# State-space layer and int4 linear layer on eight cores: low-rank product in the warm-up, gate halves between turnings of u\*B, two linear pieces in states 13 and 14, last state scaled by ScalarE

## The chip, the cores and the metric

One Trainium2 chip, all eight cores. Each core computes 512 tokens of one sequence, and no core sends anything to another. The metric is the device time of the slowest core in microseconds (us), lower is better.

## What is computed

```python
xn = layernorm(x)                                   # x: (4, 1024, 256)
# state-space layer, D = 256, STATE = 16
xc = silu(conv4(xn) + conv_b)                       # depthwise, 4 taps, along the tokens
delta = softplus(xc @ Wd.T + bd)
Bm, Cm = xc @ Wb.T, xc @ Wc.T                       # 16 columns each
h[t] = exp(-exp(log_a) * delta[t]) * h[t-1] + delta[t] * xc[t] * Bm[t]    # h: (D, 16)
y[t] = sum over the 16 states of h[t] * Cm[t]
gate = sigmoid(xn @ Wg.T + bg)
attn = (y * gate) @ Wo.T + bo
# linear layer on weights rounded to int4, with a low-rank part
ffn = xn @ quantise_int4(kernel) + bias + (xn @ a) @ b
return x + attn + ffn
```

## The kernel before

A core has two blocks of 512 tokens: PREFIX, the half of the sequence ahead of its own (zeros for an even core), and MAIN, its own. PREFIX only gives the state at which MAIN starts (`h0`). T = 512, a block is held as 4 tiles of 128 tokens, and the 256 channels as two halves h of 128 partitions. The work is written out by hand, one in-order queue per engine, with semaphores between them. Nothing is scheduled by a program.

**Start.** TensorE multiplies 36 times a tile of zeros (`keep_busy`, L870, "warm") while x loads. Then come the transposes of the normalised PREFIX (L744), its convolution (L757, depthwise taps as diagonal matrices), the transposes of MAIN, the low-rank product a·b (L881, from `low_sb`), the projections for delta (L772), B and C (L781, L836), and the turning of u = delta·xc into token layout (L801). ScalarE copies the low-rank product to `ab_sb` (L475); VectorE later adds it to the quantised kernel to give `Wff`, the weights of the linear layer (`quantise_rest`, L664 to L667). VectorE then scales the turned u by B of state 0 (`times_b_first`, L610) and copies `bp_tok`, the B of PREFIX in token layout (L695).

**State loop.** For every state n of 16:
- ScalarE: the exponentials for both blocks (L442, one of 1024 columns per half), three states ahead; a part of u·B in token layout (L461); and, one state behind, the scaling of the turned history by C (`times_c`, L452, four of 256 columns).
- GpSimd: the rest of u·B (L362), and exponentials times u of PREFIX (L351).
- VectorE: `start_state` (L601, one per half): a product with B spread over the partitions, summed to `h0`; then the scan over MAIN (L624, one per half).
- TensorE: `fill_b(n)` (L789, four transposes): spreads B of PREFIX into bank 0, and waits for `h0` of state n-1 since the bank is the only one; `turn_ub(n, h)` (L815, four transposes each) into a ring of three banks; `turn_states` (L847) turns the history back to token layout; `sum_states` (L861) adds it up over the states in banks 6 and 7.

The two halves of the gate product (`project_gate`, L823) also go through banks 6 and 7. ScalarE makes a tanh of each (L468) before banks 6 and 7 may hold the sum.

**Tail.** In state 15 each scan is cut in two parts along the tokens. VectorE scales the last history by C and adds the scaled history of state 14 in one instruction (L714), so that one sum serves both states. TensorE puts the linear layer (L830, `linear`) into the banks of the output, around the last turnings. VectorE forms gate·y (L724), TensorE adds the output product (L929), VectorE adds `xb` = x + biases (L731, `xb` from GpSimd, L382), and three DMAs store.

What sets the order around the change on TensorE is this code:

```python
            for n in range(STATE):
                if n + 1 < STATE:
                    fill_b(n + 1)
                    turn_ub(n + 1, 1)
                if n < HALVES:
                    project_gate(n)
                if 0 < n < STATE - 1:
                    for j in range(PAIRS):
                        sum_states(n - 1, j)
                for j in range(PAIRS):
                    turn_states(n, j)
```

## Time and profile before

| | |
|---|---|
| time, median of 3 runs | 115.49 us (114.88 to 116.15) |
| the profiled execution | 116.2 us |
| its slowest core (core 0), span | 114.7 us |
| the spans of the eight cores | 112.0 to 114.7 us |
| mean granted TensorE clock of the cores | 0.949 (core 0) to 0.970 (core 4) |
| busy: TensorE (PE) | 101.1 us, 88% |
| busy: VectorE (DVE) | 89.2 us, 78% |
| busy: ScalarE (ACT) | 78.4 us, 68% |
| busy: GpSimd (POOL) | 76.4 us, 67% |

The busy shares are means over the whole span. The start, the state loop and the tail have different limits, so the rows further down are read by stretch. PE is TensorE's matmul queue, PEld its weight loads. PEclk is the share of full TensorE speed that was granted.

### The profile page before, as it was taken

How to read it: one execution, taken by the hardware profiler on the slowest of the kernel's cores; microseconds unless marked ns; L12 is line 12 of the kernel's file. 1: busy time of each engine (PE TensorE's matmuls, PEld its weight loads, DVE VectorE, ACT ScalarE, POOL GpSimd, SP SyncE). 2: the span in 40 equal slices, each digit the busy share in tenths (PEclk: the TensorE clock that was granted, in tenths of full speed). 3: DMA queues.
4: the chain of work that ended last, by engine and by line, in shares of the span. 5: the costliest groups of instructions: out<-in, count | busy, mean ns of one | idle time of the engine just before them, and what ended most of it. 6: DMA issues, size and time to landing. Idle time of an engine off the chain costs nothing.

```text
span 114.7 us, 2385 instructions; the slowest of 8 cores (112.0 to 114.7 us)
## 1 busy us (share of the span) xinstructions
PE 101.1 (88%) x612; PEld 75.2 (66%) x612; DVE 89.2 (78%) x168; ACT 78.4 (68%) x133; POOL 76.4 (67%) x101
## 2 busy tenths in 40 slices
PE   3999999999986889969988899889898988999880
PEld 1334546444686775738976788679687976987650
DVE  0458295996985898482999999999999999987450
ACT  0092437159696970999999999999999997550000
POOL 3064316761628699199999999999999999920000
PEclk9999999999995556999999999999999999999997
DMA  1999100000000000000000000000000000000014
GB/s 41 258 261 277 40 0 3 0 0 6 3 0 3 0 0 0 0 0 6 0 3 0 0 6 0 0 3 6 0 0 0 3 6 0 0 0 0 6 57 126
DMA packets 3756, 3.19 MB, mean 28 GB/s; under 512 B 912, under 2 KB 3600, under 8 KB 3744
## 3 DMA queue, kind: packets, MB, share of 16 engines
q1 hardware_dynamic: 2656, 2.23, 6.6%
q10 hardware_dynamic: 1088, 0.81, 2.6%
q8 instruction: 6, 0.10, 0.4%
q14 instruction: 6, 0.05, 0.1%
HBM read 2.51 MB, written 0.52 MB: 27 GB/s over the span
## 4 chain that ended last, share of the span: by engine, by line
PE 62%; issue 13%; ACT 13%; DVE 8%; POOL 0%; DVEq 0%; ACTq 0%; POOLq 0%
PE banks L861 14%; PE banks L847 11%; PE banks L870 10%; ACT hc_tok L452 9%; PE banks L757 6%; PE banks L815 4%; PE banks L789 3%; PE banks L929 3%; PE banks L830 3%; PE banks L823 3%; ACT exps L442 2%; PE banks L772 2%; DVE exps L601 2%; PE banks L744 2%; DVE u L680 1%
## 5 line engine op out<-in xcount | busy, mean ns | idle before, releaser
L351 POOL TENSOR_TENSOR exps<-exps,u 128x1024 f32<-128x1024 f32 (+1 forms) x18 | 38.4, 2137 | 7.3 <-ACT exps L442 7.2
L624 DVE TENSOR_TENSOR_SCAN hist<-exps,h,banks 128x512 f32<-128x512 f32 (+1 forms) x32 | 38.2, 1234 | 0.5 <-DVE exps L601 0.5
L442 ACT ACTIVATE exps<-steps,a_col 128x1024 f32<-128x1024 f32 x32 | 36.7, 1256 | 0.0
L601 DVE SCALAR_TENSOR_TENSOR exps<-exps,prefix_counts_sb,banks 128x512 f32<-128x512 f32 x32 | 22.6, 741 | 6.5 <-PE banks L789 5.7
L452 ACT ACTIVATE hc_tok<-banks,bc_tok 128x256 f32<-128x256 f32 x60 | 25.2, 599 | 2.8 <-PE banks L847 2.8
L861 PE MATMUL banks<-ident_sb,hc_tok 128*128 128x128 f32 x120 | 18.4, 279 | 5.8 <-ACT hc_tok L452 3.8
L362 POOL TENSOR_SCALAR ub_tok<-u_tok,bc_tok 128x256 f32<-128x256 f32 x47 | 22.0, 495 | 0.5 <-ACT u_tok L489 0.5
L815 PE MATMUL banks<-ident_sb,ub_tok 128*128 128x128 f32 x128 | 20.6, 291 | 0.0
L861 PEld LDWEIGHTS banks<-ident_sb,hc_tok 128*128 128x128 f32 x120 | 12.7, 140 | 11.7 <-issue 11.6
L847 PE MATMUL banks<-ident_sb,hist 128*128 128x128 f32 x128 | 17.0, 273 | 0.1
L815 PEld LDWEIGHTS banks<-ident_sb,ub_tok 128*128 128x128 f32 x128 | 16.5, 151 | 0.0
L847 PEld LDWEIGHTS banks<-ident_sb,hist 128*128 128x128 f32 x128 | 14.6, 141 | 1.5 <-issue 1.4
L870 PE MATMUL banks<-warm 128*128 128x512 bf16 x38 | 11.4, 468 | 1.7 <-POOL warm L299 1.7
L789 PE MATMUL banks<-ident_sb,bp_tok 128*128 128x128 f32 x64 | 10.6, 292 | 1.6 <-DVE bp_tok L695 0.9
L870 PEld LDWEIGHTS banks<-warm 128*128 128x128 bf16 x38 | 4.3, 115 | 7.9 <-issue 5.5
L789 PEld LDWEIGHTS banks<-ident_sb,bp_tok 128*128 128x128 f32 x64 | 7.9, 147 | 2.1 <-issue 2.1
L461 ACT ACTIVATE ub_tok<-u_tok,bc_tok 128x256 f32<-128x256 f32 x13 | 8.0, 619 | 0.1
L757 PE MATMUL banks<-xn,taps 128*128 128x512 f32 x16 | 7.4, 597 | 0.2 <-issue 0.2
L772 PE MATMUL banks<-xc,WdT 128*128 128x512 f32 x16 | 7.3, 598 | 0.0
L527 DVE BATCH_NORM_STATS2 stats<-x_tok 128x6 f32<-128x256 f32 x8 | 2.8, 410 | 4.3 <-DMA x_tok<-x 4.3
L772 PEld LDWEIGHTS banks<-xc,WdT 128*128 128x128 f32 x16 | 3.0, 190 | 3.7 <-issue 3.7
L395 ACT ACT_TABLE_LOAD x1 | 1.3, 1283 | 5.8 <-DMA cols_sb<-cols 5.8
(101 smaller groups left out, 105.9 us busy)
## 6 DMA issues: line engine op xcount, KB each, us to landing
x_tok<-x SPq DMA_DIRECT2D x2, 256.0 KB, 4.9
x_tok<-x ACTq DMA_DIRECT2D x2, 256.0 KB, 5.2
WdT<-wd_t SPq DMA_DIRECT2D x1, 256.0 KB, 7.8
kern_sb<-kern ACTq DMA_DIRECT2D x1, 256.0 KB, 9.1
bias_sb<-bias SPq DMA_DIRECT2D x1, 256.0 KB, 7.2
WgT<-wg_t SPq DMA_DIRECT2D x1, 256.0 KB, 7.5
WoT<-wo_t SPq DMA_DIRECT2D x1, 256.0 KB, 7.7
out<-xn_tok SPq DMA_DIRECT2D x1, 256.0 KB, 3.0
```

The costliest lines, as they stand in the source:

```text
L351: nc.gpsimd.tensor_tensor(eu, eu, u[:, PREFIX, halves], ALU.mult).then_inc(eu_ready, halves.stop - halves.start)
L362: ins = nc.gpsimd.tensor_scalar(ub_tok_slot(n)[:, tt], u_tok[:, tt], bc_tok[:, tt, n:n + 1], 0.0, ALU.mult, ALU.add)
L442: nc.scalar.activation(exps[:, n % EXPS, h].rearrange("p c t -> p (c t)"), steps[:, h].rearrange("p c t -> p (c t)"), ACT.Exp, scale=a_col ...
L452: ins = nc.scalar.activation(hc_tok[:, n % 2, tt], hT_ps[:, tt], ACT.Identity, scale=bc_tok[:, tt, STATE + n:STATE + n + 1])
L601: nc.vector.scalar_tensor_tensor(out=eu, in0=eu, scalar=prefix_counts[:], in1=b_ps, op0=ALU.mult, op1=ALU.mult, accum_out=h0[:, n, h:h + 1 ...
L624: nc.vector.tensor_tensor_scan(hist_slot(n)[:, h, tok], decays(n, h)[:, tok], ub_ps(i)[:, tok], start, ALU.mult, ALU.add).then_inc(scanned, 1)
L757: ins = nc.tensor.matmul(conv_ps(c), taps[:, k], conv_tokens(c, h, k), start=(k == 0), stop=(k == TAPS - 1))
L789: ins = nc.tensor.transpose(b_ps[:, tt * P:(tt + 1) * P], bp_tok[:, tt, n:n + 1].broadcast_to([P, P]), ident[:])
L815: ins = nc.tensor.transpose(ub_ps(i)[:, tt * P:(tt + 1) * P], ub_tok_slot(n)[:, tt, h * P:(h + 1) * P], ident[:])
L847: ins = nc.tensor.transpose(hT_ps[:, tt, h * P:(h + 1) * P], hist_slot(n)[:, h, tt * P:(tt + 1) * P], ident[:])
L861: ins = nc.tensor.matmul(y_ps(j)[:, h, t * P:(t + 1) * P], hc_tok[:, n % 2, 2 * j + t, h * P:(h + 1) * P], ident[:], is_transpose=True, st ...
L870: nc.tensor.matmul(banks[:, bank], warm[:, 0:P], warm[:], start=True, stop=True)
```

## The change

- `low` is loaded second on SP's queue, with a semaphore of its own. Its product is made right behind 32 (not 36) warm products, and ScalarE copies it before the first copy of the transposed PREFIX. The warm products go to bank 7.
- `quantise_rest` runs on VectorE behind `times_b_first`. The copy of `bp_tok` moves from VectorE to ScalarE, in front of the copies of u.
- Gate half 0 goes between `turn_ub(0, 1)` and `turn_ub(1, 0)`, and gate half 1 ahead of `turn_states(0)`.
- The linear layer's tiles 0 and 1 are made in bank 0 in the passes n = 13 and n = 14, between B of one state and of the next. ScalarE copies each to `linear_sb`, and GpSimd adds them to `xb`. Tiles 2 and 3 go directly to their output banks.
- The last state's history is scaled by ScalarE, as all others, for each half of the tokens, and each sum of state 14 and 15 is made apart (12 + 4 transposes instead of 8).

The core of the diff:

```diff
-    WARM_UPS = 36
+    WARM_UPS = 32
+    COPIED = 2
+    FIRST_LINEAR = STATE - 1 - COPIED
-        out_tile = lambda tt: banks[:, (3, 3, 0, 1)[tt], (tt == 1) * D:((tt == 1) + 1) * D]
+        out_tile = lambda tt: banks[:, (0, 0, 3, 1)[tt], (tt == 1) * D:((tt == 1) + 1) * D]
+        linear_ps = banks[:, 0, 0:D]
...
             sp.dma_start(x_tok[:, PREFIX, 0:TT // 2], x_tiles[PREFIX][:, 0:TT // 2]).then_inc(x_loaded[PREFIX], 16)
+            sp.dma_start(low[:], low_in.rearrange("r (k d) -> r k d", k=2)).then_inc(low_loaded, 16)
             sp.dma_start(ident[:], ident_in).then_inc(ident_loaded, 16)
...
             nc.gpsimd.tensor_tensor(xb[:], x_tok[:, MAIN], bias[:, 0].unsqueeze(1).broadcast_to([P, TT, D]),
-                                    ALU.add).then_inc(xb_ready, 1)
+                                    ALU.add).then_inc(xb_link, 1)
+            for tt in range(COPIED):
+                pool.wait_ge(linear_copied, tt + 1)
+                pool.wait_ge(xb_link, 1)
+                nc.gpsimd.tensor_tensor(xb[:, tt], xb[:, tt], linear_sb[:, tt], ALU.add).then_inc(xb_ready, 1)
...
             normalise(PREFIX, range(TT - 1, TT))
+            act.wait_ge(ab_done, 1)
+            nc.scalar.copy(ab_sb[:], ab_ps).then_inc(ab_copied, 1)
             act.wait_ge(transposed, 1)
...
             state_exps(0, 1)
+            act.wait_ge(bp_done, 1)
+            nc.scalar.copy(bp_tok[:], bp_tok_ps).then_inc(bp_ready, 1)
...
                     if n + LEAD < STATE:
                         state_exps(n + LEAD, h)
+                if FIRST_LINEAR <= n < FIRST_LINEAR + COPIED:
+                    act.wait_ge(linear_done, n - FIRST_LINEAR + 1)
+                    nc.scalar.copy(linear_sb[:, n - FIRST_LINEAR], linear_ps).then_inc(linear_copied, 1)
+            times_c(STATE - 1, 0)
+            times_c(STATE - 1, 1)
...
             main_u(1)
-            quantise_rest()
             dve.wait_ge(bc_done, 1)
...
             times_b_first()
-            dve.wait_ge(bp_done, 1)
-            nc.vector.tensor_copy(bp_tok[:], bp_tok_ps).then_inc(bp_ready, 1)
+            quantise_rest()
...
             def fill_b(n):
                 if n >= 1:
                     pe.wait_ge(h0_ready, HALVES * n)
+                if n > FIRST_LINEAR:
+                    pe.wait_ge(linear_copied, n - FIRST_LINEAR)
...
             turn_ub(0, 1)
+            project_gate(0)
             turn_ub(1, 0)
-            for n in range(STATE):
-                if n + 1 < STATE:
+            for n in range(STATE - 1):
+                if FIRST_LINEAR <= n:
+                    pe.wait_ge(h0_ready, HALVES * (n + 1))
+                    linear(n - FIRST_LINEAR, linear_ps)
+                    turn_ub(n + 1, 1)
+                    fill_b(n + 1)
+                else:
                     fill_b(n + 1)
                     turn_ub(n + 1, 1)
-                if n < HALVES:
-                    project_gate(n)
-                if 0 < n < STATE - 1:
+                if n == 0:
+                    project_gate(1)
+                if n > 0:
                     for j in range(PAIRS):
                         sum_states(n - 1, j)
                 for j in range(PAIRS):
                     turn_states(n, j)
...
+            pe.wait_ge(scanned, HALVES * (STATE - 1))
+            linear(2, out_tile(2))
+            turn_states(STATE - 1, 0)
+            sum_states(STATE - 2, 0)
+            sum_states(STATE - 2, 1)
+            sum_states(STATE - 1, 0)
+            turn_states(STATE - 1, 1)
+            linear(3, out_tile(3))
             pe.wait_ge(wo_loaded, 16)
+            sum_states(STATE - 1, 1)
```

TensorE, from the first turnings of u\*B to the first turning back of a history. The names: `bp_tok` is `fill_b`, `ub_tok` is `turn_ub`, `WgT` a gate half, `hist` is `turn_states`, `hc_tok` is `sum_states`. Before:

```order
L789 MATMUL banks<-ident_sb,bp_tok 128x128 x4
L815 MATMUL banks<-ident_sb,ub_tok 128x128 x12
L789 MATMUL banks<-ident_sb,bp_tok 128x128 x4
L815 MATMUL banks<-ident_sb,ub_tok 128x128 x4
L823 MATMUL banks<-xn,WgT 128x512 x2
L847 MATMUL banks<-ident_sb,hist 128x128 x8
```

After, at the same place:

```order
L795 MATMUL banks<-ident_sb,bp_tok 128x128 x4
L821 MATMUL banks<-ident_sb,ub_tok 128x128 x8
L829 MATMUL banks<-xn,WgT 128x512 x2
L821 MATMUL banks<-ident_sb,ub_tok 128x128 x4
L795 MATMUL banks<-ident_sb,bp_tok 128x128 x4
L821 MATMUL banks<-ident_sb,ub_tok 128x128 x4
L829 MATMUL banks<-xn,WgT 128x512 x2
L855 MATMUL banks<-ident_sb,hist 128x128 x8
```

Gate half 0 moved ahead of one turning of u\*B, `fill_b(1)` and a second turning; gate half 1 now stands in front of `turn_states(0)`.

TensorE again, in the passes n = 13 and 14 and the tail; `Wff` is a tile of the linear layer, `WoT` the output product. Before:

```order
L815 MATMUL banks<-ident_sb,ub_tok 128x128 x4
L861 MATMUL banks<-ident_sb,hc_tok 128x128 x8
L847 MATMUL banks<-ident_sb,hist 128x128 x8
L830 MATMUL banks<-Wff,xn 128x256 x2
L847 MATMUL banks<-ident_sb,hist 128x128 x4
L830 MATMUL banks<-Wff,xn 128x256 x2
L847 MATMUL banks<-ident_sb,hist 128x128 x4
L830 MATMUL banks<-Wff,xn 128x256 x4
L861 MATMUL banks<-ident_sb,hc_tok 128x128 x8
L929 MATMUL banks<-WoT,yg 128x256 x8
```

After, from the second moved tile on:

```order
L836 MATMUL banks<-Wff,xn 128x256 x2
L821 MATMUL banks<-ident_sb,ub_tok 128x128 x4
L795 MATMUL banks<-ident_sb,bp_tok 128x128 x4
L866 MATMUL banks<-ident_sb,hc_tok 128x128 x8
L855 MATMUL banks<-ident_sb,hist 128x128 x8
L836 MATMUL banks<-Wff,xn 128x256 x2
L855 MATMUL banks<-ident_sb,hist 128x128 x4
L866 MATMUL banks<-ident_sb,hc_tok 128x128 x12
L855 MATMUL banks<-ident_sb,hist 128x128 x4
L836 MATMUL banks<-Wff,xn 128x256 x2
L866 MATMUL banks<-ident_sb,hc_tok 128x128 x4
L937 MATMUL banks<-WoT,yg 128x256 x8
```

A tile of the linear layer now stands ahead of `fill_b(15)`, one before and one behind the last turnings, and the sums are cut in 12 and 4.

ScalarE in the same passes, after:

```order
L465 ACTIVATE hc_tok<-banks,bc_tok 128x256 x4
L474 ACTIVATE ub_tok<-u_tok,bc_tok 128x256
L455 ACTIVATE exps<-steps,a_col 128x1024 x2
L465 ACTIVATE hc_tok<-banks,bc_tok 128x256 x4
L526 COPY linear_sb<-banks 128x256
L465 ACTIVATE hc_tok<-banks,bc_tok 128x256 x4
L526 COPY linear_sb<-banks 128x256
L465 ACTIVATE hc_tok<-banks,bc_tok 128x256 x8
```

Each copy stands behind the four scalings by C of the state before; before the change the last twelve scalings stood there without a copy between, and the last four were VectorE's.

## Rows read from the trace of the kernel before

**Rows 1.** The page's first line: span of the slowest core.

```profile
span 114.7 us, 2385 instructions; the slowest of 8 cores (112.0 to 114.7 us)
```

**Rows 2.** Busy time by stretch: from:to and length, PE, PEld, DVE, ACT, POOL, then granted clock.

```profile
57.70:92.30 34.60, 30.98 (x253) 27.24 (x254) 34.08 (x57) 34.60 (x63) 34.24 (x39) 1.00 0.01 2
...
34.80:45.00 10.20, 8.57 (x31) 6.54 (x31) 8.30 (x16) 6.54 (x9) 8.64 (x11) 0.50 0.00 1
45.05:50.00 4.95, 4.67 (x28) 3.11 (x27) 3.04 (x7) 4.36 (x8) 2.35 (x4) 1.00 0.00 0
```

**Rows 3.** Timeline of ScalarE, 34 to 50.5: start us, us, what, [idle before, releaser].

```profile
39.97 2.18 ACT L442 ACTIVATE exps<-steps,a_col 128x1024 f32<-128x1024 f32 x2
45.64 0.69 ACT L468 ACTIVATE gate_t<-banks,cols_sb 128x512 f32<-128x512 f32 x1 [3.50 <-PE banks L823]
...
48.70 1.55 ACT L452 ACTIVATE hc_tok<-banks,bc_tok 128x256 f32<-128x256 f32 x4
50.13 0.71 ACT L468 ACTIVATE gate_t<-banks,cols_sb 128x512 f32<-128x512 f32 x1
```

**Rows 4.** Timeline of TensorE's products, 33 to 46.

```profile
33.20 1.97 PE L781 MATMUL banks<-WbcT,xc 128*128 128x16 f32 x16
36.11 1.08 PE L789 MATMUL banks<-ident_sb,bp_tok 128*128 128x128 f32 x4 [0.94 <-DVE bp_tok L695]
...
40.45 1.09 PE L789 MATMUL banks<-ident_sb,bp_tok 128*128 128x128 f32 x4 [0.69 <-DVE exps L601]
...
42.18 3.31 PE L823 MATMUL banks<-xn,WgT 128*128 128x512 f32 x4
```

**Rows 5.** Timeline of TensorE's products, 10.8 to 20.

```profile
10.82 1.67 PE L870 MATMUL banks<-warm 128*128 128x512 bf16 x7
12.33 1.04 PE L744 MATMUL banks<-ident_sb,xn_tok 128*128 128x128 f32 x8
...
18.67 1.12 PE L881 MATMUL banks<-low_sb 16*128 16x256 f32 x4
19.72 0.70 PE L772 MATMUL banks<-xc,WdT 128*128 128x512 f32 x1
```

**Rows 6.** Timeline of ScalarE, 13 to 20.

```profile
13.02 0.58 ACT L408 COPY xn<-banks 128x512 f32<-128x512 f32 x1 [3.65 <-PE banks L744]
...
14.18 1.08 ACT L402 ACTIVATE xn_tok<-x_tok,neg_mean_rstd,rstd 128x256 f32<-128x256 f32 x2
...
18.55 0.62 ACT L424 ACTIVATE xc<-conv_acc 128x512 f32<-128x512 f32 x1
```

**Rows 7.** Timeline of SyncE's queue: the DMA of `low`.

```profile
4.10 1.13 SPq L274 DMA_DIRECT2D low_sb<-low  x1
```

**Rows 8.** Timeline of GpSimd: the end of MAIN's statistics.

```profile
12.49 0.20 POOL L319 TENSOR_TENSOR neg_mean_rstd<-neg_mean,rstd 128x4 f32<-128x4 f32 x1
```

**Rows 9.** Timeline of VectorE, 31 to 36.

```profile
31.86 0.42 DVE L664 TENSOR_SCALAR q_val<-q_val 128x512 f32<-128x512 f32 x1
...
33.65 0.22 DVE L690 COPY bc_tok<-banks 128x64 f32<-128x64 f32 x1
...
35.75 0.21 DVE L695 COPY bp_tok<-banks 128x64 f32<-128x64 f32 x1
```

**Rows 10.** Timeline of GpSimd, 44 to 52.

```profile
48.95 2.36 POOL L351 TENSOR_TENSOR exps<-exps,u 128x1024 f32<-128x1024 f32 x1 [2.60 <-ACT exps L442]
```

**Rows 11.** Timeline of ScalarE, 90 to 115: the scaling of state 12.

```profile
94.93 1.83 ACT L452 ACTIVATE hc_tok<-banks,bc_tok 128x256 f32<-128x256 f32 x4
```

**Rows 12.** Timeline of VectorE, 90 to 115: first products of states 14 and 15, last scaling.

```profile
95.53 0.75 DVE L601 SCALAR_TENSOR_TENSOR exps<-exps,prefix_counts_sb,banks 128x512 f32<-128x512 f32 x1
...
99.46 0.75 DVE L601 SCALAR_TENSOR_TENSOR exps<-exps,prefix_counts_sb,banks 128x512 f32<-128x512 f32 x1
...
103.79 1.64 DVE L714 SCALAR_TENSOR_TENSOR hc_tok<-banks,bc_tok,hc_tok 128x256 f32<-128x256 f32 x4
```

**Rows 13.** Timeline of TensorE's products, 90 to 115: last linear tiles, output products.

```profile
104.27 1.89 PE L830 MATMUL banks<-Wff,xn 128*128 128x256 f32 x8
...
107.55 3.69 PE L929 MATMUL banks<-WoT,yg 128*128 128x256 f32 x16 [0.51 <-DVE yg L724]
```

88 lines of the change are left out of this document (33 added, 55 removed).

## The prediction

> **What bounds the kernel now.** The order of reading: the span, then the busy time per stretch for the engine that never rests, then the timeline of that engine back to its last pause, then the timelines of those it paused for.
>
> The profiled execution took 116.2 us, of which the slowest core spans 114.7 [rows 1]; the 1.5 us around it are not touched. In the middle of the state loop (57.7 to 92.3) ScalarE is busy 34.60 of 34.60 us, GpSimd 34.24, VectorE 34.08, TensorE 30.98 [rows 2]. ScalarE sets the pace, so the loop ends earlier only if ScalarE enters it earlier. Its last long pause stands just ahead: it finishes the exponentials of state 2 at 42.15 (39.97 + 2.18) and starts the tanh of gate half 0 at 45.64, after 3.50 us of waiting for the gate product; the first scaling by C (state 0) starts at 48.70, 3.06 us behind that tanh [rows 3]. The gate product stands behind fill_b(1) and turn_ub(1,1) on TensorE; fill_b(1) itself waited 0.69 us for VectorE's first products. All of this runs at half clock (0.50 granted from 34.80 to 45.00, full from 45.05; the levels are 1.2 and 2.4 GHz) [rows 2, 4]. So 3.5 us of the bounding engine are lost there, and the loop behind it carries them to the end.
>
> **The change, part by part.** Times are those of core 0 of before.
>
> *Warm-up.* Seven warm products start within 1.51 us (10.82 to 12.33), 0.216 each; four fewer save 0.86. The low-rank product costs 1.05 (18.67 to the next at 19.72, its 1.12 less overlap) [rows 5]. The transposes of the prefix start 0.2 later, at 12.5. ScalarE now copies ab in front of xT: the product's result is there at about 12.7, a 512-column copy holds the engine about 0.5, until 13.2; the xT copy would start then anyway (13.02 + 0.2). Nothing more is lost; without that luck it costs up to 0.5 [rows 6]. Behind transposes(MAIN) the 1.05 disappears, but the delta product must wait for the second silu: 18.55 + 0.62 + 0.2 = 19.37, plus a handoff of 0.15, is 19.5 instead of 19.72. **From there on everything is 0.2 earlier.** The DMA of `low` took 1.13 us to issue [rows 7]; in second place on SP's queue it moves the issue of ident and of half of x MAIN 1.1 later. The worst is that the MAIN statistics chain ends 1.1 later, 13.8 instead of 12.69 (12.49 + 0.20); the first user on ScalarE starts at 14.18 [rows 6, 8]. Hidden, 0.4 to spare.
>
> *VectorE order.* quantise_rest held VectorE from 31.86 to 33.65, and bc_tok and the four u\*B products followed, 33.65 to 35.75, then bp_tok [rows 9]. Now the products come first: u is done at 31.7, the turned u at 32.7, four times 0.40 ends at 34.4. quantise_rest then runs to 36.2, before B of state 0 is there for VectorE (at 36.5, below): hidden, 0.3 to spare.
>
> *bp_tok on ScalarE.* project_bp ends at 35.17 (33.20 + 1.97), now 34.97 [rows 4]. ScalarE is free by then. A 64-column copy on ScalarE from PSUM is not in this trace; below, it can't be under nothing, above, it is at most the 0.58 of a 512-column copy [rows 6]; VectorE's of the same form took 0.21 [rows 9], and I take 0.2. The Trainium skill ("VectorE: DVE Perf Modes", errata table) gives 172 cycles plus one per element, as an estimate 0.20. With two handoffs fill_b(0) starts at 35.4 instead of 36.11 (0.7 earlier), and the u_tok copies 0.2 earlier, so ScalarE's exponentials of state 2 end at 41.95.
>
> *Gate half 0 between turnings.* At half clock eight transposes took 1.73 (40.45 to 42.18), 0.86 for four, so fill_b(0) and two turnings end at 38.0 and the gate half (a pass has four times the columns of a transpose: 0.86 each, four of them) at 41.4 at the latest [rows 4]. Its tanh can start at 41.7: ScalarE is no longer waiting when it gets there at 41.95. TensorE then owes the rest before ScalarE's first scaling by C: three blocks of four, gate half 1 (now ahead of turn_states(0), not behind it) and the first turning of states. At full clock each block of four and each pass of a gate half takes half of the above, 0.43 or 0.44; with gate half 0 that is 1.74 + 1.31 + 1.74 + 0.44 = 5.2 us after 38.0, the double at half clock. If the clock rises at r, it ends at 38.0 + 5.2 + (r - 38.0)/2. ScalarE wants it at 41.95 + 3.06 = 45.0. **All hangs on r.** Before, the clock came back 4.6 us after TensorE's last pause (work from 40.45, clock at 45.0), and had not in the 3.7 us of work from 36.11 to the pause [rows 2, 4]. After the change TensorE has no pause from 35.4 on, since fill_b(1) finds h0 ready (39.6) when it is reached past 40. So r is about 40, and TensorE is done at 44.2, under ScalarE's 45.0. With r = 42 it is 45.4 with the handoff. I take 45.0 instead of 48.70: **3.7 us earlier**, 3.3 at r = 42. The work from 36.11 to the pause, which did not lift the clock, speaks for a later r, the work from 40.45 for mine; the first taken alone gives rival 1 below. The Trainium skill ("TensorE: Matmul & The Clock Gate", the HAM clock gate) states that the low clock is the resting state and that activity releases it: by that rule r moves with the end of the last pause and the gain is the 3.7, by the row at 36.11 alone it is 1.8.
>
> Does anyone else hold the loop back then? TensorE has 3.6 us of air in 34.6. GpSimd has 0.4 [rows 2]; it waited 2.60 us for ScalarE's exponentials ahead of state 3 [rows 10], and its own queue starts 0.2 earlier, so it can come 2.8 earlier, not 3.7. The rest, 0.9, is hidden as far as its products lie ready before VectorE asks. VectorE asks for those of state n only behind B of state n, more than a state behind ScalarE's exponentials, so I cost it at nothing; if GpSimd held, it is 0.5 to 0.9.
>
> *Linear pieces in states 13 and 14.* This is a cost. fill_b(14) now waits for ScalarE's copy of linear piece 0, and that copy stands in ScalarE's queue behind the four scalings of state 12, which start at 94.93 (four issues of 0.36, as from 48.70 to 50.13; last result 96.76) [rows 3, 11]. So the copy is done at about 97.0, B of state 14 at 97.5, and VectorE, which started state 14 at 95.53, starts it about 2.1 late. Behind fill_b(14), done at 97.4, TensorE has sum 12, turn 13 and one turning (0.87 + 0.87 + 0.44, to 99.6), the second linear piece (0.86, half of the 1.73 that two took), a turning (100.9), and fill_b(15) at 101.1, when ScalarE's copy is there. VectorE starts state 15 at 101.8 instead of 99.46 [rows 12, 13]: **2.4 late**. From there the tail is shorter. The two-part scans end 4.33 behind its start, as from 99.46 to 103.79 (106.15); turning 15,1 ends at 107.1; ScalarE scales it in two (108.1); sum; the output products start at 108.7. Before, they started at 107.55, since VectorE took 1.64 for four scalings and TensorE spent 1.7 on two linear pieces [rows 12, 13]. Piece 2 and 3 now lie in TensorE's waits. So the tail costs **1.15 net**. Bounds: 0 if the copies hid, 2.9 if nothing of the tail were won back. The additions on GpSimd (two of about 0.74) are done by 103, hidden.
>
> **Sum:** 3.5 + 0.2 earlier at the start, 1.15 later at the end, 2.6 in all (2.55 rounded up): span 112.1, the profiled execution 113.6; on the median of 115.49, **112.9**.
>
> **Rivals.**
> 1. *The clock comes back no earlier* (r = 45.0). For it: 3.7 us of transposes from 36.11 did not lift it. Against: they were followed by a pause. TensorE is then done at 46.7, the scaling starts at 46.9, 1.8 earlier; with the tail 0.65 in all: 114.8.
> 2. *The copies cost nothing*, since TensorE's own queue covers them. Against: the 94.93 row [rows 11]. 3.75 earlier: 111.8.
> 3. *The tail wins nothing back*: the 2.4 and a further late copy stay, 3.2 in all: 114.9.
> 4. *Slower: the clock falls in the tail.* TensorE gets a new pause of about 0.9 us before fill_b(14) and shorter ones in states 14 and 15, on all cores. If the clock falls there, turning, sums, linear piece 3 and the output products (0.44 + 0.88 + 0.86 + 3.5 = 5.7) run doubled: 115.49 - 2.6 + 5.7 = 118.6. It makes the kernel slower from 2.6 us of such work on, by over 1% from 3.75: if the clock is low when the output products start. Against: 0.4 us pauses in each state of the loop left the clock at 1.00 [rows 2], and work stays dense around these. The Trainium skill (same page, the section on psum-queue cycling) states that frequent short pauses between groups of products can bring the clock down; by that rule this rival gives 118.6, and the trace so far agrees only for the sparse stretch before 34.8.
>
> **How the numbers follow.** Forecast 0.72 (112.2 to 113.9: r from under 41 to 42, tail 0.8 to 1.7, a spread of before of 0.6 to either side); rival 1 0.08, 2 0.08, 3 0.06, 4 0.06. A measurement can tell about 1%, 1.15 us. Faster: forecast and rival 2, 0.80. Within 1%: rivals 1 and 3, 0.14. Slower: rival 4, 0.06. The range takes in forecast and rival 2, with the edges of the bounds: 111.6 to 114.4.
>
> **What would show it.** ScalarE's wait before the first tanh under 0.5 instead of 3.50; granted clock back near 40 to 42 on every core; state 0's scaling near 45; then, 3.7 earlier than before throughout the loop, VectorE idle about 2 us before state 14, waiting for fill_b; output products about 2.6 earlier than 107.55. Wrong if the clock returns past 43, if VectorE's pause before state 14 is missing or double, or if the granted clock dips in the tail.

## The result and the profile after

The changed kernel takes **114.47 us** (median of 13 runs, 114.09 to 114.76), the kernel before, beside it, 115.87 (13 runs, 114.88 to 116.32). The ratio is 0.9882, with a 95% interval of 0.9857 to 0.9907: faster by 1.2%. Forecast were 112.9 and a range of 111.6 to 114.4. The direction is right, the size is not: 1.4 us instead of 2.6. The profiled execution took 114.44 us. In some executions the cores of one die take over 1% longer than those of the other; ratios and intervals leave these out.

The page's span line of the changed kernel, against [rows 1]:

```profile
span 112.9 us, 2412 instructions; the slowest of 8 cores (112.0 to 112.9 us)
```

Busy time by stretch on core 5 (columns: stretch, busy us of PE, PEld, DVE, ACT, POOL with instruction counts, granted clock, DMA share, GB/s), against [rows 2]:

```profile
54.60:89.20 34.60, 30.98 (x253) 27.24 (x254) 34.18 (x57) 34.60 (x63) 34.60 (x39) 1.00 0.01 2
34.90:41.60 6.70, 5.93 (x18) 4.04 (x18) 5.93 (x9) 5.86 (x10) 5.61 (x7) 0.50 0.00 1
```

ScalarE still never rests in the loop, and GpSimd is now busy for all of it as well. Half clock lasts until 41.68 on this core, not 45.05. ScalarE's timeline there, against [rows 3]:

```profile
35.60 0.21 ACT L499 COPY bp_tok<-banks 128x64 f32<-128x64 f32 x1 [0.89 <-PE banks L785]
35.70 1.08 ACT L502 COPY u_tok<-banks 128x512 f32<-128x512 f32 x2
...
42.31 0.67 ACT L481 ACTIVATE gate_t<-banks,cols_sb 128x512 f32<-128x512 f32 x1
...
45.55 1.21 ACT L465 ACTIVATE hc_tok<-banks,bc_tok 128x256 f32<-128x256 f32 x3
```

The wait of 3.50 us ahead of the first tanh is gone. The first scaling by C starts at 45.55 instead of 48.70: 3.15 us earlier. TensorE, against [rows 4, 5]:

```profile
11.58 1.13 PE L881 MATMUL banks<-low_sb 16*128 16x256 f32 x4
12.64 1.09 PE L748 MATMUL banks<-ident_sb,xn_tok 128*128 128x128 f32 x8
...
19.78 1.10 PE L776 MATMUL banks<-xc,WdT 128*128 128x512 f32 x2 [0.68 <-ACT xc L437]
...
33.23 1.95 PE L785 MATMUL banks<-WbcT,xc 128*128 128x16 f32 x16
35.95 1.09 PE L795 MATMUL banks<-ident_sb,bp_tok 128*128 128x128 f32 x4 [0.77 <-ACT bp_tok L499]
...
38.54 3.45 PE L829 MATMUL banks<-xn,WgT 128*128 128x512 f32 x4
```

The tail, ScalarE and VectorE, against [rows 11, 12]:

```profile
91.80 1.82 ACT L465 ACTIVATE hc_tok<-banks,bc_tok 128x256 f32<-128x256 f32 x4
93.22 0.66 ACT L526 COPY linear_sb<-banks 128x256 f32<-128x256 f32 x1
...
94.83 0.75 DVE L619 SCALAR_TENSOR_TENSOR exps<-exps,prefix_counts_sb,banks 128x512 f32<-128x512 f32 x1 [2.57 <-POOL exps L358]
...
99.10 0.75 DVE L619 SCALAR_TENSOR_TENSOR exps<-exps,prefix_counts_sb,banks 128x512 f32<-128x512 f32 x1 [0.49 <-PE banks L795]
```

and TensorE, against [rows 13]:

```profile
94.03 0.62 PE L795 MATMUL banks<-ident_sb,bp_tok 128*128 128x128 f32 x4 [0.95 <-ACT linear_sb L526]
...
106.07 3.62 PE L937 MATMUL banks<-WoT,yg 128*128 128x256 f32 x16
```

State 12's scaling starts at 91.80 instead of 94.93, so the loop carried the gain through (3.13). From there to the output products before took 107.55 - 94.93 = 12.62, now 106.07 - 91.80 = 14.27: the tail costs 1.65. With 0.27 less behind the output products (6.83 instead of 7.10; that stretch takes 6.3 to 7.1 on the cores of before, so it is no gain of the change) the spans differ by -3.13 + 1.65 - 0.27 = -1.75, 114.65 to 112.9. The medians differ by 1.4, since the profiled execution of before (116.2) lay above its median and that of the changed kernel on it.

### The profile page after: what moved, and what is told of

The parts are those of the page before. It is cut to its first block, busy times and chain, and to the rows that moved or that the text cites. A ratio compares the mean times of both kernels' runs of the same rounds, so it can differ in the third digit from the quotient of the medians.

```text
span 112.9 us, 2412 instructions; the slowest of 8 cores (112.0 to 112.9 us)
## 1 busy us (share of the span) xinstructions
PE 99.9 (89%) x616; PEld 74.4 (66%) x616; DVE 88.6 (79%) x163; ACT 80.9 (72%) x140; POOL 78.2 (69%) x103
## 4 chain that ended last, share of the span: by engine, by line
PE 75%; ACT 12%; issue 8%; ACTq 1%; POOL 0%; DVE 0%; DVEq 0%; POOLq 0%
PE banks L866 16%; PE banks L855 12%; ACT hc_tok L465 10%; PE banks L875 9%; PE banks L821 7%; PE banks L761 6%; PE banks L776 6%; PE banks L829 4%; PE banks L795 4%; PE banks L937 3%; PE banks L785 2%; PE banks L836 2%; PE banks L844 2%; PE banks L807 1%; PE banks L881 1%
## 5 line engine op out<-in xcount | busy, mean ns | idle before, releaser
L465 ACT ACTIVATE hc_tok<-banks,bc_tok 128x256 f32<-128x256 f32 x64 | 26.8, 587 | 6.3 <-PE banks L855 6.2
L866 PE MATMUL banks<-ident_sb,hc_tok 128*128 128x128 f32 x128 | 19.4, 278 | 4.9 <-ACT hc_tok L465 3.5
L866 PEld LDWEIGHTS banks<-ident_sb,hc_tok 128*128 128x128 f32 x128 | 13.7, 140 | 10.2 <-issue 10.1
L821 PE MATMUL banks<-ident_sb,ub_tok 128*128 128x128 f32 x128 | 19.9, 282 | 0.0
L821 PEld LDWEIGHTS banks<-ident_sb,ub_tok 128*128 128x128 f32 x128 | 15.9, 147 | 1.4 <-issue 1.3
L875 PE MATMUL banks<-warm 128*128 128x512 bf16 x34 | 10.5, 480 | 1.7 <-POOL warm L306 1.7
L795 PE MATMUL banks<-ident_sb,bp_tok 128*128 128x128 f32 x64 | 10.1, 283 | 1.8 <-ACT linear_sb L526 0.9
```

What stands on the lines that cost most here:

```text
L465: ins = nc.scalar.activation(hc_tok[:, n % 2, tt], hT_ps[:, tt], ACT.Identity, scale=bc_tok[:, tt, STATE + n:STATE + n + 1])
L795: ins = nc.tensor.transpose(b_ps[:, tt * P:(tt + 1) * P], bp_tok[:, tt, n:n + 1].broadcast_to([P, P]), ident[:])
L821: ins = nc.tensor.transpose(ub_ps(i)[:, tt * P:(tt + 1) * P], ub_tok_slot(n)[:, tt, h * P:(h + 1) * P], ident[:])
L866: ins = nc.tensor.matmul(y_ps(j)[:, h, t * P:(t + 1) * P], hc_tok[:, n % 2, 2 * j + t, h * P:(h + 1) * P], ident[:], is_transpose=True, st ...
L875: nc.tensor.matmul(banks[:, bank], warm[:, 0:P], warm[:], start=True, stop=True)
```

## The experiments

"Before" was timed beside each group of runs: 115.9 us for experiments 1 to 4, 115.67 for 5, 6, 7 and 9, 116.0 for 8, 10, 11 and 12. Times are medians, ratios to that "before" have 95% intervals; where two experiments of different groups are compared, the ratios are the safer figures. TensorE's clock first rises anywhere from 4.3 to 7.7 us, differently per core and run, so starts are compared between cores on which it rose at the same time, given in brackets (before: 7.50).

### 1. The start alone

The changed kernel with the old tail, that is, without the last two points of the change. The cut shows TensorE's loop against that of before; nothing else in that loop differs:

```diff
-                if n < HALVES:
-                    project_gate(n)
+                if n == 0:
+                    project_gate(1)
```

> The start of the changed kernel (low-rank product in the warm-up, the new VectorE order, bp_tok copied by ScalarE, the gate halves between the turnings) with the tail of the kernel before. My theory: the whole gain sits in the first scaling by C, which starts 3.15 us earlier in the changed kernel (45.55 against 48.70), and the loop carries it; so the first scaling of state 12 starts near 91.8 and the span is about 114.65 - 3.15 = 111.5, 3.1 us less than before and about 1.4 less than the changed kernel. Rival: the loop or the tail has a hold of its own (GpSimd's share of the sums), then the output products stay near 106 and the span near 112.9, as in the changed kernel.

Measured: 112.97 us, ratio 0.9734 (0.9698 to 0.9771). On core 0 (7.49) the first scaling by C starts at 45.52, state 12's at 91.79, the output products at 104.43. The slowest core spans 111.3. **The start's edits gain 2.9 us.** The rival falls: nothing downstream has a hold of its own. One thing neither expected, in the list of cores:

```profile
core 0: 110.7 us, clock 0.969
core 1: 109.8 us, clock 1.000
core 2: 110.0 us, clock 1.000
...
core 7: 109.8 us, clock 1.000
```

On three cores the clock never fell.

### 2. The tail alone

Before, with the last two points of the change. On ScalarE:

```diff
+                if FIRST_LINEAR <= n < FIRST_LINEAR + COPIED:
+                    act.wait_ge(linear_done, n - FIRST_LINEAR + 1)
+                    nc.scalar.copy(linear_sb[:, n - FIRST_LINEAR], linear_ps).then_inc(linear_copied, 1)
+            times_c(STATE - 1, 0)
+            times_c(STATE - 1, 1)
```

> The start of the kernel before with the tail of the changed kernel (linear pieces in states 13 and 14, the last state scaled by ScalarE). My theory: the tail costs 1.65 us from state 12's first scaling (94.93) to the output products: these at about 94.93 + 14.27 = 109.2 instead of 107.55, the span about 116.1 to 116.3 against 114.65, slower by 1.2 to 1.4 per cent. Rival: the tail only looks dearer because the changed kernel reaches it earlier and meets GpSimd's work there; then the span is within 0.4 us of before.

Measured: 117.14 us as the median of four. The two executions that may be compared took 116.53 and 116.81, against 115.76 to 116.31 of before (median 115.84): 0.8 us slower, too few for an interval. The trace of core 1 (7.05) decides: state 12's scaling at 94.71, and

```profile
97.77 0.75 DVE L616 SCALAR_TENSOR_TENSOR exps<-exps,prefix_counts_sb,banks 128x512 f32<-128x512 f32 x1 [2.58 <-POOL exps L357]
...
109.02 1.25 PE L935 MATMUL banks<-WoT,yg 128*128 128x256 f32 x5
```

14.31 us to the output products, as in the changed kernel (14.27), and not 12.62 as before. The tail costs the same wherever the loop ends, and the rival falls. In the traces the halves add up: the output products come 3.12 earlier in experiment 1 (104.43 for 107.55) and 1.69 later by this tail, together 1.43 earlier, and 1.48 in the changed kernel.

### 3. The gate halves alone

```diff
             turn_ub(0, 1)
+            project_gate(0)
             turn_ub(1, 0)
...
# in the loop: half 1 as in experiment 1
```

> Before with only the halves of the gate projection moved between the turnings of u*B (half 0 ahead of the second pair's halves, half 1 ahead of the first turning of states). My theory: this alone makes TensorE's clock rise earlier, near 41 to 42 us rather than 45.05 on core 0, and takes away ScalarE's wait of 3.50 us ahead of the first tanh; the first scaling by C at 45.3 to 45.8, the span 111.3 to 111.9. The rest of the start (low-rank product, VectorE's order, bp_tok) is then worth 0.2 us at most either way. Rival: without fill_b(0)'s earlier start and VectorE's new order the turnings come later and half of the gain is lost: first scaling at 47, span near 113.

Measured: 112.88 us, ratio 0.973 (0.9665 to 0.9796), as much as experiment 1. On core 4 (7.61):

```profile
38.76 3.37 PE L823 MATMUL banks<-xn,WgT 128*128 128x512 f32 x4
...
42.28 0.69 ACT L468 ACTIVATE gate_t<-banks,cols_sb 128x512 f32<-128x512 f32 x1
...
45.69 1.20 ACT L452 ACTIVATE hc_tok<-banks,bc_tok 128x256 f32<-128x256 f32 x3 [0.24 <-PE banks L847]
```

The clock rose at 41.74 and the scaling started at 45.69. **Two moved calls are the gain.** The rest of the start together brings 0.15 on such a late core (45.69 to 45.55), but costs on the early ones: on core 0 here (5.74) the first tanh starts at 41.25 and the scaling at 44.66, in experiment 1 on core 4 (5.83) at 42.26 and 45.32. The slowest spans are 110.8 to 111.3 here and 111.2 to 111.5 there. The medians hide it, since two of the four executions took 1.9 and 2.3 us more than their slowest span, and not 1.5 (experiment 7 shows where such time goes).

### 4. The pause filled, the order kept

```diff
             turn_ub(1, 0)
+            pe.wait_ge(u_tok_ready, PAIRS)
+            keep_busy(6, 3)
```

(Three such products, not six groups as the text on record says.)

> Before with six groups of idle-keeping products put into TensorE's pause of 0.69 us ahead of the third turning of u*B (39.8 to 40.45); the order of the gate halves stays as it was. Theory of the clock: TensorE stays at half clock because its work there is broken; with the pause filled, the clock rises before the gate halves, these run at full clock (0.9 us a half instead of 1.8), the first tanh starts near 44.2 instead of 45.64 and the span falls by 1.0 to 1.5 us. Rival (order alone counts, the pause does not matter): the granted clock rises at 44 to 45 as before, the first tanh stays at 45.6 and the span at 114.65, or 0.2 us more.

Measured: 114.04 us, ratio 0.9825 (0.9778 to 0.9873). On core 3 (7.32) the clock came back at 41.45, and

```profile
39.46 1.49 PE L870 MATMUL banks<-warm 128*128 128x512 bf16 x3
...
41.97 1.88 PE L823 MATMUL banks<-xn,WgT 128*128 128x512 f32 x4
...
44.00 0.69 ACT L468 ACTIVATE gate_t<-banks,cols_sb 128x512 f32<-128x512 f32 x1 [1.94 <-PE banks L823]
```

The clock theory holds: against core 1 of before (7.36; clock back at 44.90, tanh at 45.54) three useless products in the pause, with the old order, bring the full clock 3.45 us sooner and the tanh 1.54 us. It is so on every core: counted from the core's own first rise, the clock came back after 37.5 us on all eight cores of before and after 34.1 us on all eight here. Of the 3.50 us of waiting 1.94 stay; with the new order they go too (experiment 3).

### 5. The last state on ScalarE alone

Experiment 1 with ScalarE's scaling of the last state, the linear pieces in their old place. On TensorE states 14 and 15 are summed apart (12 + 4 transposes), which the cut leaves out.

```diff
+            times_c(STATE - 1, 0)
+            times_c(STATE - 1, 1)
...
-                ins.then_inc(last_hc_ready, 1)         # with VectorE's loop above it
```

> The changed kernel's start, the linear pieces where they stood before, and of the new tail only this: the last state is scaled by ScalarE per half and states 14 and 15 are summed apart. It splits the 1.65 us that the new tail costs. My theory: all of the cost, and more, comes from the copies of the linear pieces ahead of the filling of B, which start states 14 and 15 late; the last state on ScalarE wins a little back: from the first product of state 15 to the output products 7.0 to 7.9 us, against 8.09 with VectorE's scaling (96.34 to 104.43) and 6.97 in the changed kernel, so the span is 110.3 to 111.1 against 111.0 of the kernel with the old tail. Rival: ScalarE's scaling in four steps of 0.36 and the extra sum cost TensorE more than VectorE's 1.64; then the output products come 0.5 later than with the old tail and this edit carries part of the 1.65.

Measured: 112.47 us, ratio 0.9703 (0.9641 to 0.9765). Core 4: first product of state 15 at 96.09, output products at 104.13, 8.04 us, against 8.09 in experiment 1. The 0.5 us between the medians lies within the intervals. **This edit costs nothing; what is left for the 1.65 are the linear pieces in states 13 and 14.** That is by difference: the pieces alone were not run.

### 6. The first linear piece copied by VectorE

The changed kernel, with ScalarE's copy kept for the second piece alone and this on VectorE:

```diff
+                if n == FIRST_LINEAR:               # VectorE, behind state 13's scans
+                    dve.wait_ge(linear_done, 1)
+                    nc.vector.tensor_copy(linear_sb[:, 0], linear_ps).then_inc(linear_copied, 1)
```

> The changed kernel with one edit: the first linear piece is copied out of PSUM by VectorE behind state 13's scans, where VectorE waits 2.57 us, instead of by ScalarE behind the four scalings of state 12. My theory: the piece lies in PSUM at 92.65, ScalarE gets to it at 93.22 and is done at 93.88, and all of state 14 waits for that; VectorE can be done at 92.95, so state 14 starts about 0.9 earlier (93.9 instead of 94.83) and everything behind it too: span 112.0, 0.8 to 0.9 less than the changed kernel. Rival: VectorE's start of state 14 waits for GpSimd's last product (done at 94.76), which is what the profile names as the releaser; then nothing moves and the span stays at 112.9.

Measured: 113.69 us, ratio 0.9807 (0.976 to 0.9854), 0.8 under the changed kernel; slowest span 112.2 instead of 112.9. VectorE of core 6:

```profile
92.50 0.42 DVE L725 COPY linear_sb<-banks 128x256 f32<-128x256 f32 x1 [0.49 <-PE banks L839]
93.87 0.75 DVE L619 SCALAR_TENSOR_TENSOR exps<-exps,prefix_counts_sb,banks 128x512 f32<-128x512 f32 x1 [0.94 <-PE banks L798]
```

State 14 starts 2.33 behind state 12's scaling (91.54), not 3.03, and the output products 13.57 behind it, not 14.27. So the copy gated state 14. The releaser named in the changed kernel's row, GpSimd, was a coincidence: its last product ended at 94.76, between the end of TensorE's B (94.65) and VectorE's start. Here VectorE starts at 93.87, while the same product of GpSimd runs on to 94.73.

### 7. TensorE's two pauses around the prefix's B filled

```diff
 (experiment 1's kernel)
             project_bc()
+            pe.wait_ge(ab_copied, 1)
+            keep_busy(6, 1)
             turn_u()
             project_bp()
+            keep_busy(0, 3)
             pe.wait_ge(bp_ready, 1)
```

> The changed kernel's start with the old tail, and TensorE's two pauses around the B of the prefix filled: one idle-keeping product after the projection of B and C (pause of 0.31) and three after that of the prefix's B (pause of 0.77). If it is such pauses that let the clock fall at 33 to 36 us, it stays at 1.00 on all cores: then, as on the three cores of the unfilled kernel where it did not fall, the first scaling by C comes at 44.3 to 44.5 instead of 45.5 on the slowest core, and the span at 109.8 to 110.3 instead of 111.3. Rival: the fall has another cause (the many narrow products of 0.12 us each), the clock falls as before on five cores or more and the span stays at 111.0 to 111.5.

Measured: the clock stays at full on all eight cores (0.998 to 1.000 over the span), the slowest span is 110.7 instead of 111.3. On core 2 (7.56) the first scaling is at 45.27 instead of 45.52, less than forecast:

```profile
42.22 0.67 ACT L477 ACTIVATE gate_t<-banks,cols_sb 128x512 f32<-128x512 f32 x1
...
45.27 1.18 ACT L461 ACTIVATE hc_tok<-banks,bc_tok 128x256 f32<-128x256 f32 x3
```

The 44.3 to 44.5 came from three cores whose clock had first risen at 5.57 to 5.79, so their whole start was 0.9 earlier (delta product at 18.81 to 18.92, not 19.75). **With the clock at full throughout, the first scaling gains only 0.25:** from the tanh to the scaling ScalarE does not wait here, it needs the 3.05 us itself.

But the execution takes 113.67, more than experiment 1's 112.97, since 2.8 us lie around the span and not 1.5. The DMA view shows why. Experiment 1, core 0, from 104 to 107 us, and this kernel, core 0, from 110.8 to 114, behind its last instruction:

```profile
q8 instruction: 1, 0.02, 2.3%
```

```profile
q8 instruction: 1, 0.02, 2.5%
```

Columns: queue and kind, packets, MB, share of the 16 engines. One fetch of instructions (0.02 MB; the 20 KB of my next expectation is this rounded figure) had lain under the output products. Now it comes on four cores after everything else. Experiment 3 has the same on two cores: on core 0 the fetch comes at about 112.5, the last instruction ends at 110.6, and 2.3 us lie around the slowest span.

### 8. The same with a program of the old length

```diff
-    WARM_UPS = 32
+    WARM_UPS = 28
```

> The kernel with the filled pauses, with four warm-up products fewer (28 instead of 32), so that TensorE's program is as long as without the fills. With the fills the slowest core spanned 110.7, but the execution took 2.8 us more than that (1.5 in the others), and a transfer of 20 KB on the instruction queue stood behind the last instruction on four cores. My theory: the program's length moved that fetch; with the old length it stands near 105 us again, the time around the span is 1.5, and the execution takes 112.2 or less, down to 111.4 if the four warm-up products moved the whole start earlier (0.216 each at full clock, the prefix's transposes stand right behind them). The clock stays at 1.00. Rival: the 2.8 us come from the fills in another way or from the clock at the end, and the execution stays at 113.6.

Measured: 111.68 us, ratio 0.962 (0.9552 to 0.9688); 1.5 us around the slowest span of 110.2. The fetch is back ahead of the end on all cores. Four fewer products shorten the start too, so the whole is 2.0 under experiment 7: 1.3 from the time around the span (1.5 to 1.6 us in all four executions, 2.8 to 2.9 in those of experiment 7), the rest from the warm-up (slowest spans 109.8 to 110.2, against 110.7 to 111.1).

### 9. bp_tok by VectorE

Experiment 1 with:

```diff
-            act.wait_ge(bp_done, 1)
-            nc.scalar.copy(bp_tok[:], bp_tok_ps).then_inc(bp_ready, 1)
...
             times_b_first()
+            dve.wait_ge(bp_done, 1)
+            nc.vector.tensor_copy(bp_tok[:], bp_tok_ps).then_inc(bp_ready, 1)
             quantise_rest()
```

> The changed kernel's start with the old tail, but bp_tok is copied by VectorE, ahead of the rest of the quantisation, and not by ScalarE. It measures the term 'bp_tok on ScalarE'. On ScalarE the copy starts 0.37 us after the product's signal. My theory: that delay belongs to ScalarE's first copy behind the exponentials, so VectorE's copy starts under 0.15 us after the signal, fill_b(0) starts 0.2 to 0.3 earlier (35.7 instead of 35.95), and the u_tok copies on ScalarE start at 35.46 again, 0.24 earlier; the rest of the quantisation ends at about 38.3 and VectorE's first product of state 0 comes 0.7 later (38.3), still hidden by gate half 0. Span within 0.3 us of 111.0. Rival: VectorE's later start on state 0 delays fill_b(1), the span rises by 0.5 or more.

Measured: 112.28 us, ratio 0.9692 (0.9653 to 0.973). Core 4 (7.27):

```profile
34.48 1.05 ACT L496 COPY u_tok<-banks 128x512 f32<-128x512 f32 x2
...
35.28 0.23 DVE L701 COPY bp_tok<-banks 128x64 f32<-128x64 f32 x1 [0.69 <-PE banks L788]
...
35.66 1.08 PE L796 MATMUL banks<-ident_sb,bp_tok 128*128 128x128 f32 x4 [0.48 <-DVE bp_tok L701]
```

B is spread 0.29 earlier, but the larger part I had not seen: the copies of `u_tok` start at 34.48, not 35.70. The changed kernel holds them behind `bp_tok`, though u has long been ready. Under half clock most of it drowns in the wait for the gate (first scaling at 45.26). In the changed kernel core 4 (7.29) has it at 45.42, so 0.16 is left. On a half-clock core that rose early it is more: 44.79 (core 7, 6.35) instead of 45.34 (experiment 1, core 6, 6.43). Where the clock did not fall, the scaling comes at 43.49 (core 3, 5.62) instead of 44.29 (experiment 1, core 1, 5.58). The slowest spans are 110.5 to 110.8 in the compared executions, against 111.2 to 111.5 in experiment 1.

### 10. u_tok ahead of bp_tok, both on ScalarE

Experiment 1 with ScalarE's two lines for `bp_tok` behind its loop of `u_tok` copies.

> The changed kernel's start with the old tail, bp_tok still copied by ScalarE, but behind the two copies of u_tok and not ahead of them. With VectorE's copy of bp_tok (the run before) the copies of u_tok started at 34.48 instead of 35.70 on a core with the same start, and on cores whose clock did not fall the first tanh came 1.1 to 1.5 us earlier. My theory: it is the place in ScalarE's queue, ahead of u_tok, that costs, not the engine: here the copies of u_tok start at 34.5 too, that of bp_tok at 35.6, fill_b(0) at 35.9 to 36.0, and the first scaling by C on full-clock cores comes as early as with VectorE's copy (43.0 to 43.5), on the others at 45.3 to 45.6. Median within 0.4 us of 112.3. Rival: the copies of u_tok were held by something else; then their start stays at 35.7 and the median at 113.0.

Measured: 113.03 us, ratio 0.9735 (0.9687 to 0.9783). Half of the theory holds. The copies start at 34.65 on core 2 (7.63), and on the six cores whose clock first rose before 5.6 us the first scaling comes at 42.90 to 43.23. On the slowest core, core 2, it does not:

```profile
35.59 0.22 ACT L499 COPY bp_tok<-banks 128x64 f32<-128x64 f32 x1
...
42.18 0.69 ACT L477 ACTIVATE gate_t<-banks,cols_sb 128x512 f32<-128x512 f32 x1 [0.87 <-PE banks L830]
...
45.59 0.84 ACT L461 ACTIVATE hc_tok<-banks,bc_tok 128x256 f32<-128x256 f32 x2 [0.25 <-PE banks L854]
```

There TensorE at half clock sets the time, and it starts with B, at 35.96 here. With VectorE's copy and the same first rise (experiment 11, core 0, 7.58) B starts at 35.65 and the scaling at 45.41. So place and engine both count: with a full clock the place, on a late core at half clock the engine, 0.18.

### 11. VectorE's order without the low-rank product's move

Experiment 3 with:

```diff
-            quantise_rest()
             dve.wait_ge(bc_done, 1)
...
             nc.vector.tensor_copy(bp_tok[:], bp_tok_ps).then_inc(bp_ready, 1)
+            quantise_rest()
```

> Before with the gate halves moved and VectorE's order changed (u*B and bp_tok first, the rest of the quantisation behind), and the low-rank product left where it stood, behind the transposes of MAIN. Against the kernel with only the gate halves moved it prices VectorE's order; against the one with the low-rank product in the warm-up and bp_tok on VectorE (112.28) it prices the move of the low-rank product. My theory: the move of the product is worth nothing (delta product at 19.72 before, 19.78 after), so the times agree within 0.4 us: 112.0 to 112.6; VectorE's order is worth 0.5 to 0.8 against 112.88. Prediction's step as a rival: the move is worth 0.2, then 112.5.

Measured: 112.16 us, ratio 0.9692 (0.964 to 0.9745). With the low-rank product moved (experiment 9) the ratio is 0.9692 as well: **the move is worth nothing** that shows. Against experiment 3 (0.973) the order gains 0.4% with intervals that overlap, and 0.3 us in the trace (first scaling at 45.41 on core 0, 7.58, against 45.69), so its size stays open.

### 12. What the runs point to, together

Experiments 5, 8 and 9 in one: old linear pieces, last state on ScalarE, VectorE's order and copy, both pauses filled, 28 warm-up products.

> What the runs so far point to, together: low-rank product early, gate halves between the turnings, VectorE's new order with bp_tok copied by VectorE ahead of the quantisation, the two pauses of TensorE filled, 28 warm-up products, linear pieces in the old place, last state scaled by ScalarE. If the parts add up: clock at 1.00 on all cores, first scaling by C at 44.4 at the latest (43.49 on a core whose clock rose at 5.6, and 0.9 for one at 7.5), less up to 0.8 from the shorter warm-up; span 109.5 to 110.0, execution 111.0 to 111.5. Rival: with the fetch of instructions behind the end again it is 112.4; or the shorter warm-up delays the clock's first rise and gives its 0.8 back.

Measured: **110.95 us** (110.58 to 111.27), ratio 0.9572 (0.9532 to 0.9612): 4.3% under before, and 3.5 us under the changed kernel; the parts add up to a little more than forecast (slowest span 109.4). ScalarE of core 5 (6.61):

```profile
33.75 1.05 ACT L495 COPY u_tok<-banks 128x512 f32<-128x512 f32 x2
...
40.32 0.67 ACT L476 ACTIVATE gate_t<-banks,cols_sb 128x512 f32<-128x512 f32 x1
...
43.57 1.57 ACT L460 ACTIVATE hc_tok<-banks,bc_tok 128x256 f32<-128x256 f32 x4
```

ScalarE goes from its exponentials to the scaling without a wait. On core 0 (7.44) the prefix's transposes start at 11.72 and the delta product at 18.87, 0.9 earlier than in the changed kernel: the whole front stands behind the warm-up.

## Why the prediction was wrong, point by point

Three steps failed. The start gained 3.15 us and not 3.7, mostly since the copy of `bp_tok` held up ScalarE's queue, in part since the clock came back later. The tail cost 1.65 and not 1.15. And the median did not lie 0.7 under the profiled execution.

- **What bounds the kernel: right.** The first scaling by C set the loop, and the loop carried its gain unchanged (3.15 at state 0, 3.13 at state 12). GpSimd didn't hold it: the forecast's nothing there was right, though it is now busy 34.60 of 34.60.
- **Gate halves and the clock: mechanism right, r mis-sized.** The wait of 3.50 us vanished and the clock came back earlier on every core (experiment 3 shows these two calls as the cause, experiment 4 that the pause counted). But r was not 40. The last pause ended at 35.95, not 35.4, and the clock came back up to 5.7 us behind it: 41.68. I had taken the 4.6 of one core's row, although the other row in hand, 3.7 us of work from 36.11 without a return, spoke for a later one. There is no fixed delay behind a pause to take: in the changed kernel it is 3.9 to 5.7 us, and what is the same on all eight cores is the return at 34.1 us behind the core's own first rise.
- **bp_tok on ScalarE: the larger part of the start's miss.** The copy's 0.2 was right (0.21). The forecast had fill_b(0) 0.7 earlier and the copies of `u_tok` 0.2 earlier; measured were 0.16 earlier (36.11 to 35.95) and 0.24 later (35.46 to 35.70). What is queued behind the waiting instruction was not priced: the two copies, and with them all of ScalarE's exponentials (experiments 9 and 10).
- **How the start's 3.7 became 3.15.** The first scaling came 0.55 later than the forecast's 45.0. Of this 0.36 lies ahead of the tanh, in ScalarE's own queue: it started at 42.31 and not 41.95, since the copies of `u_tok` came late. The other 0.18 is TensorE's: from the tanh to the scaling it took 3.24 us on core 5, against 3.05 on cores 1, 2, 6 and 7, where the clock was back by 41.11, and on experiment 7's core 2, where it never fell. The forecast's formula for TensorE holds, if fed with the measured end of the turnings (38.54) and the measured r: 45.31, and with a handoff of some 0.2 about the 45.55. So with r = 40 the scaling would have come at about 45.4 (an estimate, 42.31 and 3.05), and not at 45.0: the step that failed in the main is "the u_tok copies 0.2 earlier", and r is the smaller part.
- **Warm-up: wrong sign of a small term.** The issue of `low` took 0.45 us in second place on SP's queue, not 1.13; the seventh issue was the long one in both kernels (`low` before, `prefix_counts` now, 1.02 on this core), so the length went with the place. Forecast 0.2 earlier from the delta product on; measured 19.72 to 19.78. The prefix's transposes came 0.31 later and not 0.2 (four warm-up products gave 0.75, the low-rank product took 1.06), the second silu 0.36 later (18.55 to 18.91), and the delta product follows it. Experiment 11: the move is worth nothing.
- **VectorE's order: half right.** `quantise_rest` was put at 1.8 us and took 2.95 (34.65 to 37.60), with GpSimd's products running beside it. The 0.3 to spare became a first product of state 0 at 37.60 instead of 37.37. Gate half 0 hid it.
- **Tail: the term of 1.15 was mis-sized; it is 1.65.** State 14 started 3.03 behind state 12's scaling (forecast 2.7), state 15 7.3 behind (6.9), the output products 14.27 (13.8). The chain was right link by link: the copy behind four scalings, B behind the copy, VectorE's pause (2.57, experiment 6). Short was the way from the copy's end to VectorE's start: 0.95 us (93.88 to 94.83), two handoffs of 0.15 and 0.18 and TensorE's 0.62, where about 0.5 was put. Rival 2, that the copies hide, falls; so does rival 4, since the clock stayed at 1.00 in the tail (columns as above):

```profile
92.00:106.07 14.07, 12.47 (x92) 10.47 (x91) 8.83 (x16) 7.07 (x19) 7.27 (x6) 1.00 0.00 0
```

Rival 3's mechanism is false too, for from state 15 on 1.1 us are won back (6.97 instead of 8.09). By difference this comes with the linear pieces being out of the way, as the scaling on ScalarE alone brings 0.05 (experiment 5). Rival 1 falls with the clock back at 41.68 at the latest. The measured 114.47 lies nearer to the times of rivals 1 and 3 (114.8 and 114.9) than to the forecast, but neither mechanism showed.
- **Sum and range.** The start gave 3.15 for 3.7 and the tail cost 1.65 for 1.15; less the 0.27 won behind the output products that is 0.8, the span of 112.9 for 112.1. Of the 1.57 us between forecast and median the other half is a step of its own: the median was taken to lie 0.7 under the profiled execution, as before. It did not (114.47 and 114.44). Of this 0.38 is the median of three: beside the changed kernel "before" took 115.87, not 115.49. The rest is that the cores are now level. Before, their spans ran from 112.0 to 114.7 with the time of the clock's first rise, now from 112.0 to 112.9, and seven of eight start the first tanh between 42.25 and 42.32. Half clock alone does not level them: in experiment 3, with half clock on all eight cores too, the first tanh starts from 41.00 to 42.28. It is again the place of `bp_tok`. Its product ends late on early cores too, whose clock falls sooner (at 33.21 on core 7, 34.85 on core 5), and ScalarE waits for it with u ready. Core 7 of the changed kernel (5.90), and core 0 of experiment 3 (5.74):

```profile
35.54 0.21 ACT L499 COPY bp_tok<-banks 128x64 f32<-128x64 f32 x1 [1.65 <-PE banks L785]
```

```profile
34.62 1.07 ACT L489 COPY u_tok<-banks 128x512 f32<-128x512 f32 x2 [0.78 <-DVE ub_tok L610]
```

The range allowed for both terms of the sum, and not for this, and ended 0.07 too low.

By the rule of the Trainium skill cited in the prediction ("TensorE: Matmul & The Clock Gate", the HAM clock gate), activity releases the low clock. The trace agrees in kind: without the pause at 40 us, or with it filled, the clock came back earlier on every core, but 3.9 to 5.7 us behind the last pause. The rule on frequent short pauses, cited in rival 4 from the same page, is not borne out in this tail: pauses of 0.95 us and shorter ahead of the B of states 14 and 15 left the clock at 1.00 on all cores.

## What to carry to other kernels

Where an engine waits once, just ahead of the loop it bounds, look for the one product it waits for and move that ahead in its producer's queue; two moved calls gave all of the gain here. When two cores are compared, take such on which the clock first rose at the same time. Before a copy is moved to another engine, write down what is queued behind it there: a 0.2 us copy with a wait in front of it held ready work back by 1.2 us. A pause of TensorE of 0.7 us cost 1.9 us of the whole here (experiment 4), since the clock stayed low behind it, so fill it with products that end before the real work is ready, and then look at the time around the span as well.

## What the runs showed that was not expected

- **A fetch of instructions behind the end can cost 1.3 us outside the span.** Four more products on TensorE put it behind the last instruction on four of eight cores; four fewer elsewhere took it back (experiments 7 and 8). Length alone does not tell: before and experiments 3 and 11 have the same 612 products on TensorE as experiment 7, and there the fetch came behind a core's end on one core, on two, and on none. Why wasn't tried. The Trainium skill ("Runtime: NRT & Kernel Launch", instruction fetch mechanics) states that engines fetch their program block by block while they run, which is mostly hidden. The trace agrees where the last fetch lies under the output products or before them, as on all cores of the changed kernel; in experiments 3 and 7 it had nothing left to hide under.
- **Four idle-keeping products can keep the clock from falling at all.** In the profiled executions it fell at 33 to 36 us on three to eight cores without them (experiments 1 to 6 and 9 to 11), and on none with them (7, 8, 12). It is not sure in every execution: in one of the others of experiment 12 a core has a mean granted clock of 0.984.
- **ScalarE started a copy 0.42 us after the products it waited for had ended** (35.18 to 35.60; the ends of products are modelled), where VectorE took 0.10 (35.18 to 35.28, experiment 9) and ScalarE itself 0.09 for `ab_sb` in the warm-up (12.71 to 12.80). It stood behind exponentials with a wait of 0.89. The cause stays open.
- **Two of VectorE's quantisation steps of 512 columns took 0.71 and 1.30 us instead of 0.42 and 0.43** beside GpSimd's products:

```profile
34.65 0.71 DVE L682 TENSOR_SCALAR q_val<-q_val 128x512 f32<-128x512 f32 x1
35.47 1.30 DVE L683 TENSOR_SCALAR q_val<-q_val 128x512 f32<-128x512 f32 x1
```

GpSimd's two products of 512 columns ran from 33.80 to 36.48; before, the steps had run at 31.86 to 32.81, with GpSimd idle. In experiment 9 the second of these steps started at 36.56, behind them, and took 0.52. The Trainium skill ("SBUF — State Buffer", two separate sides) states that VectorE in a two-port mode and GpSimd lock a shared pair of ports against each other. The trace agrees, with 0.3 to 0.9 us a step; no run tries it by itself.
